# Splitting four numerators of a recurrence between three engines, and three reorderings, in a gated attention-and-FFN kernel

### Which function is being tuned?

```python
# x, ctx: (8, 512, 1024) f32;  w1: (4096, 1024);  w2: (1024, 4096)
def wkv(time_decay, time_first, k, v):            # per batch and channel, over 512 steps
    w = -exp(time_decay); u = time_first
    def step((aa, bb, pp), (kt, vt)):             # in max-shifted form
        y_t = (e^{pp} aa + e^{u+kt} vt) / (e^{pp} bb + e^{u+kt})
        aa, bb = decayed aa + e^{kt} vt, decayed bb + e^{kt}
def dyn_quant_linear(x, w, b):                    # one scale for all of x, one per row of w
    qx, sx = quant_per_tensor(x); qw, sw = quant_per_channel(w)
    return matmul(qx, qw.T) * (sx * sw) + b
x = x + tanh(g_xattn) * wkv(time_decay, time_first, layernorm(x), ctx)
x = x + tanh(g_ffn) * dyn_quant_linear(gelu(dyn_quant_linear(layernorm(x), w1, b1)), w2, b2)
```

### What was edited?

In four of the eight channel tiles (0, 2, 5, 7) the numerator no longer comes from the DVE instruction: ACT scales the transposed e^k v by e^u into a tile `NUM`, and POOL adds the scanned state to it. In these tiles DVE scans the denominator first, has a one-column copy of its own for each of the two, and its instruction covers the denominator alone. The scanned states get two buffers. The negative mean of the second layer norm goes from DVE to POOL (sums) and ACT (scale), and one of the four maxima one tile later. Between the recurrence and the FFN the last y product comes after three of the four turns of w1, 44 matmuls stand in for 30, and the fourth transpose of x's first tile comes before the first half of the first product. In the second product's first block ACT copies U2 before it scales parts 4 and 5 of the next block, and DVE rounds the first four parts of the next block before it forms the operand HS4.

```diff
-        STATE = words(12288, 2 * T).rearrange("p (a s) -> p a s", a=2)
+        STATE = [words(at, n).rearrange("p (a s) -> p a s", a=2)[:, :, 0:T] for at, n in ((12800, 1024), (12288, 2048))]
+        NUM = words(15872, T)
...
+        BY_POOL = (0, 2, 5, 7)
...
+        def split_before(n_batch, s):
+
+            return len(BY_POOL) * n_batch + sum(k < s for k in BY_POOL)
...
-        X2_MAX = {4: (0,), 5: (1,), 7: (2, 3)}
+        X2_MAX = {4: (0,), 6: (1,), 7: (2, 3)}
         AHEAD = 2
-        WARM_X = 30
+        WARM_X = 44
...
+                def add_state(b, s):
+
+                    pool.wait_ge(scans, 3 * (NC * b + s) + 3)
+                    pool.wait_ge(num_act, split_before(b, s) + 1)
+                    ge(pool, y_T, NC * b + s - 1)
+                    nc.gpsimd.tensor_tensor(ND[s % 2][:, 0, :], NUM, STATE[s % 2][:, 0, :], ALU.add
+                                            ).then_inc(num_pool, 1)
+
+                def x2_mean(b):
+                    pool.wait_ge(x2_ready, X2_PER * (b + 1))
+                    link(nc.gpsimd.tensor_tensor(acc[:, :, 0:2], acc[:, :, 0:2], acc[:, :, 2:4], ALU.add))
+                    nc.gpsimd.tensor_tensor(x2s[:, :], acc[:, :, 0], acc[:, :, 1], ALU.add).then_inc(sum_ready, 1)
...
                     for s in range(NC):
+                        if s in BY_POOL:
+                            add_state(b, s)
                         if s < 2:
                             ekv(b, gen, par, 1, (2 * s, 2 * s + 1))
+                        if s == 3 and not first:
+                            x2_mean(b - 1)
...
+                def x2_mean(b):
+                    act.wait_ge(sum_ready, b + 1)
+                    apart()
+                    nc.scalar.activation(nm2[:, bass.ds(NT * b, NT)], x2s[:, :], ACT.Identity, scale=-1.0 / D
+                                         ).then_inc(nm2_ready, 1)
...
+                def scale_num(b, s):
+
+                    n = NC * b + s
+                    act.wait_ge(kv_T, n + 1)
+                    ge(act, num_pool, split_before(b, s))
+                    nc.scalar.activation(NUM, bank(2 * (s % 2)), ACT.Identity, scale=eu[:, s:s + 1]
+                                         ).then_inc(num_act, 1)
+
                 def batch(b, gen_next, par, first, last):
                     for s in range(NC):
+                        if s < NC - 1:
+                            if s + 1 in BY_POOL:
+                                scale_num(b, s + 1)
+                        elif not last and 0 in BY_POOL:
+                            scale_num(b + 1, 0)
                         reciprocal(NC * b + s, s)
...
                     copy_e5(B)
+                    if first:
+                        copy_u2(B)
                     if more:
                         scale_h(B + 1, (4, 5))
-                    copy_u2(B)
+                    if not first:
+                        copy_u2(B)
...
-                def scan(n, s):
+                def scan_one(state, kv, s, a):
+                    nc.vector.tensor_tensor_scan(out=state[:, a, 1:T], data0=dec[:, s:s + 1].to_broadcast([P, T - 1]),
+                                                 data1=kv[:, a, 0:T - 1], initial=0.0, op0=ALU.mult, op1=ALU.add
+                                                 ).then_inc(scans, 1)
+
+                def scan(b, n, s):
...
-                    nc.vector.tensor_copy(STATE[:, :, 0:1], kv[:, :, 0:1]).then_inc(scans, 1)
...
+                    if s - 2 in BY_POOL:
+                        dve.wait_ge(num_pool, split_before(b, s - 2) + 1)
+                    elif s < 2 and s + NC - 2 in BY_POOL:
+                        ge(dve, num_pool, split_before(b - 1, s + NC - 2) + 1)
+                    if s in BY_POOL:
+                        nc.vector.tensor_copy(state[:, 1, 0:1], kv[:, 1, 0:1])
+                        scan_one(state, kv, s, 1)
+                        dve.wait_ge(num_act, split_before(b, s) + 1)
+                        nc.vector.tensor_copy(state[:, 0, 0:1], kv[:, 0, 0:1]).then_inc(scans, 1)
+                        scan_one(state, kv, s, 0)
+                    else:
+                        nc.vector.tensor_copy(state[:, :, 0:1], kv[:, :, 0:1]).then_inc(scans, 1)
+                        for a in range(2):
+                            scan_one(state, kv, s, a)
+                    part = slice(1 if s in BY_POOL else 0, 2)
+                    dve.wait_ge(scans, 3 * n + (2 if s in BY_POOL else 3))
                     ge(dve, y_T, n - 1)
-                    nc.vector.scalar_tensor_tensor(out=ND[s % 2], in0=kv, scalar=eu[:, s:s + 1],
-                                                   in1=STATE[:, :, 0:T], op0=ALU.mult, op1=ALU.add
+                    nc.vector.scalar_tensor_tensor(out=ND[s % 2][:, part, :], in0=kv[:, part, :], scalar=eu[:, s:s + 1],
+                                                   in1=state[:, part, :], op0=ALU.mult, op1=ALU.add
                                                    ).then_inc(nd_ready, 1)
...
-                        if s == 2 and not first:
-                            x2_mean(b - 1)
...
-                own(nc.vector.memset(STATE[:, :, :], 0.0))
...
                 evict_w1a(0)
                 evict_w1a(1)
+                evict_w1a(2)
                 x2_mean(LAST)
-                evict_w1a(2)
                 evict_w1a(3)
...
-                    if more:
+                    if more and not first:
                         round_h(B + 1, 0, nx)
...
                         for q8 in (1, 2, 3):
-                            round_h(B + 1, q8, nx)
+                            if not first:
+                                round_h(B + 1, q8, nx)
...
                     dve.wait_ge(hs_ready, 4)
+                    for q8 in range(4):
+                        round_h(1, q8, 1)
                     for half in range(2):
                         nc.vector.tensor_tensor(HS4[0][:, c[half], :], HA2[0][:, 0, c[half], :], HS2[0][:, c[half], :],
...
                 batch(LAST, 1, False, True)
-                y_product(LAST, NC * NB - 1, NC - 1)
                 pe.wait_ge(nd_ready, NC * NB)
                 for i in range(G0):
+                    if i == G0 - 1:
+                        y_product(LAST, NC * NB - 1, NC - 1)
                     pe.wait_ge(w1a_b, i + 1)
...
                 pe.wait_ge(x2_max, NTT)
-                for t in range(3):
+                for t in range(NT):
                     xq_transpose(0, t)
                 first_half(0)
-                xq_transpose(0, 3)
```

More of the change, by code:

```diff
@@ L112, in flamingo_wkv_ffn @@
         EK = [words(8192 + i * 2048, 2048).rearrange("p (t c) -> p t c", t=NT) for i in range(2)]
-        STATE = words(12288, 2 * T).rearrange("p (a s) -> p a s", a=2)
-        ND = [words(13312 + i * 1024, 1024).rearrange("p (a s) -> p a s", a=2) for i in range(2)]
-        TGI = words(15360, P)
+        STATE = [words(at, n).rearrange("p (a s) -> p a s", a=2)[:, :, 0:T] for at, n in ((12800, 1024), (12288, 2048))]
+        ND = [words(13824 + i * 1024, 1024).rearrange("p (a s) -> p a s", a=2) for i in range(2)]
+        NUM = words(15872, T)
+        TGI = sb("tgi", [P, P], F32)[:, :]
         SQ = [words(E_W + i * D, D) for i in range(2)]
@@ L230, in flamingo_wkv_ffn @@
         nm2_ready, tgi_ok = sem("nm2_ready"), sem("tgi_ok")
+        num_act, num_pool, sum_ready = sem("num_act"), sem("num_pool"), sem("sum_ready")
         kv_T, scans, nd_ready, recip, y_ready, y_T, x2_ready = (
@@ L573, in x_coefs @@
                     nc.gpsimd.tensor_scalar(kb[:, c], kb[:, c], -1.0, -SHIFT, ALU.mult, ALU.add).then_inc(x_coef, 1)
-                POOL_LINKS = 6
+                POOL_LINKS = 7
+                def add_state(b, s):
[8 more added lines that the diff above has]
+                    nc.gpsimd.tensor_tensor(x2s[:, :], acc[:, :, 0], acc[:, :, 1], ALU.add).then_inc(sum_ready, 1)
                 def ekv(b, gen, par, hf, tiles):
@@ L582, in ekv, with divide, batch @@
                         nc.gpsimd.tensor_tensor(v, v, EK[hf][:, t, :], ALU.mult).then_inc(ekv_ready, 1)
-                def divide(n, s):
+                def divide(b, n, s):
                     pool.wait_ge(recip, n + 1)
+                    if s in BY_POOL:
+                        pool.wait_ge(num_pool, split_before(b, s) + 1)
                     nd = ND[s % 2]
                     nc.gpsimd.tensor_tensor(nd[:, 0, :], nd[:, 0, :], nd[:, 1, :], ALU.mult).then_inc(y_ready, 1)
-                def batch(b, gen, gen_next, par, last):
+                def batch(b, gen, gen_next, par, first, last):
                     for s in range(NC):
+                        if s in BY_POOL:
+                            add_state(b, s)
                         if s < 2:
                             ekv(b, gen, par, 1, (2 * s, 2 * s + 1))
+                        if s == 3 and not first:
+                            x2_mean(b - 1)
                         if s == 3 and not last:
@@ L596, in batch @@
```

(31 more changed lines are left out.)

### Where does the old version spend its time?

The page is one execution under the profiler, slowest core; times in us unless marked ns, Lnnn a source line. Parts: engine busy times, 40 slices in busy tenths (PEclk is TensorE's granted clock), DMA queues, the critical chain, the costliest instruction groups (busy, mean ns, idle before and its releaser), DMA issues.

```text
span 1201.2 us, 18223 instructions
## 1 busy us (share of the span) xinstructions
PE 1085.3 (90%) x5415; PEld 594.4 (49%) x5415; DVE 931.5 (78%) x1189; ACT 628.2 (52%) x944; POOL 402.3 (33%) x357
## 2 busy tenths in 40 slices
PE   3777777766779999999999999998999999999998
PEld 2766666656555444444444444433444444444443
DVE  6999999999878667564646464898888788878883
ACT  5788888886678433333333333354454445444530
POOL 2655556554401232423222332601321122112311
PEclk9888888998789999999999999999999999999999
DMA  7343535433118999898899889995877777777752
GB/s 280 141 166 116 210 144 205 169 121 131 70 44 225 282 302 336 257 287 236 278 261 279 274 248 288 276 305 199 291 243 249 257 284 248 258 249 283 254 192 105
DMA packets 196099, 271.54 MB, mean 226 GB/s; under 512 B 82992, under 2 KB 148576, under 8 KB 194272
## 3 DMA queue, kind: packets, MB, share of 16 engines
q1 hardware_dynamic: 196064, 271.12, 68.5%
HBM read 151.54 MB, written 100.66 MB: 210 GB/s over the span
## 4 chain that ended last, share of the span: by engine, by line
PE 69%; DVE 11%; issue 9%; ACT 5%; POOL 3%; DMA 2%; SPq 1%; ACTq 0%; DVEq 0%; POOLq 0%
PE psum L1542 28%; PE psum L1573 27%; DVE arena L947 4%; PE psum L1586 4%; PE psum L1492 4%; DVE arena L952 3%; PE psum L1418 2%; PE psum L1441 1%; DMA arena<-arena 1%; ACT arena L751 1%; ACT arena L744 1%; POOL arena L587 1%; POOL arena L582 1%; PE psum L1501 1%; PE psum L1445 1%
## 5 line engine op out<-in xcount | busy, mean ns | idle before, releaser
L1542 PE MATMUL psum<-arena 128*128 128x512 bf16 x1776 | 383.6, 379 | 0.0
L1573 PE MATMUL psum<-arena 128*128 128x512 f16 x1520 | 332.5, 380 | 4.6 <-ACT arena L908 4.6
L1542 PEld LDWEIGHTS psum<-arena 128*128 128x128 bf16 x1776 | 173.8, 98 | 209.3
L870 ACT ACTIVATE arena<-psum,cols,sc 128x1024 f32<-128x1024 f32 x111 | 133.7, 1204 | 252.3 <-PE psum L1542 246.5
L1573 PEld LDWEIGHTS psum<-arena 128*128 128x128 f16 x1520 | 149.0, 98 | 185.5 <-ACT arena L908 5.1
L1204 DVE TENSOR_REDUCE hmax<-arena 128x1024 f32 (+1 forms) x111 | 134.5, 1218 | 135.8 <-ACT arena L870 135.4
L891 ACT ACTIVATE arena<-arena,one 128x1024 f32<-128x1024 f32 x125 | 152.7, 1237 | 85.5 <-DMA arena<-h_spill 82.9
L676 POOL TENSOR_TENSOR arena<-arena 128x1024 f32<-128x1024 f32 x32 | 83.7, 2624 | 301.4 <-DMA arena<-x_spill 280.5
L947 DVE TENSOR_TENSOR_SCAN arena<-dec,psum 128x511 f32<-128x511 f32 x128 | 148.3, 1200 | 0.3 <-issue 0.3
L1286 DVE TENSOR_SCALAR arena<-arena 128x1024 f16<-128x1024 f32 x128 | 115.8, 909 | 41.7 <-ACT arena L891 41.6
L1418 PE MATMUL psum<-identf,arena 128*128 128x128 f32 x505 | 82.1, 316 | 48.6 <-DVE arena L952 27.7
(11 more groups left out here) (150 smaller groups left out, 1184.2 us busy)
## 6 DMA issues: line engine op xcount, KB each, us to landing
arena<-h_spill SPq DMA_DIRECT2D x128, 512.0 KB, 4.5
h_spill<-arena SPq DMA_DIRECT2D x112, 512.0 KB, 4.4
arena<-in_L_ffn_w_dram SPq DMA_DIRECT2D x36, 512.0 KB, 4.8
arena<-in_ctx_dram SPq DMA_DIRECT2D x16, 1024.0 KB, 11.2
x_spill<-arena SPq DMA_DIRECT2D x8, 2048.0 KB, 6.6
arena<-x_spill SPq DMA_DIRECT2D x32, 512.0 KB, 5.5
out_dram<-arena SPq DMA_DIRECT2D x32, 512.0 KB, 2.8
arena<-in_x_dram SPq DMA_DIRECT2D x7, 2048.0 KB, 8.0
```

The costliest lines, as they stand in the source:

```text
L870: nc.scalar.activation(HST[slot].rearrange("p (a s) -> p a s", a=2), psum[:, 2 * (slot % 2):2 * (slot % 2) + 2, :], ACT.Gelu, scale=sc1[:, ...
L1542: last = nc.tensor.matmul(bank(2 * (slot % 2) + h), W1S[jj][:, c, :], xqT(2 * tg_ + h)[:, c, :], start=(c == 0), stop=(c == NC - 1))
L1573: last = nc.tensor.matmul(bank(k), lhs[:, i, :], rhs[:, i, :], start=(i == 0 and not onto), stop=(i == KH - 1), skip_group_check=onto)
```

### How fast was the old version?

| | before |
|---|---|
| time, median of 3 runs | 1203.16 us |
| profiled execution, its own time | 1203.02 us |
| its span in the trace | 1201.2 us |
| PE busy | 1085.3 us (90%) |
| DVE busy | 931.5 us (78%) |
| ACT busy | 628.2 us (52%) |
| POOL busy | 402.3 us (33%) |
| chain that ended last | PE 69%, DVE 11%, issue 9%, ACT 5%, POOL 3%, DMA 2% |

### Faster or slower?

New time over old: 0.9888, so faster.

The kernel after takes 1189.05 us (median of 4 runs, 1188.33 to 1191.41) against 1202.99 us for the kernel before beside it: 13.9 us less, a ratio of 0.9888 with a 95% interval of 0.9874 to 0.9902. The forecast was 1187 us, between 1180 and 1197. The profiled execution took 1189.30 us, its span is 1187.5 us.

What follows compares the result with a forecast made beforehand. Vector engine bounds the recurrence, TensorE's slow first half the FFN's start, the wait for ScalarE's copy the second product's first block; 12 + 3 + 2.6, about 17 us: 1186 us. Predicted 1187 us, 8 in 10 between 1180 and 1197.

Steps and rivals of the forecast that it cites:

- the three terms: Gains predicted for the recurrence (12 us), ahead of the FFN (3 us) and the second product's first block (2.6 us).
- The recurrence: Recurrence: split numerators and moved mean save 2.3 us per batch, 1.5 after waits, 12 us over eight batches.
- The halved instruction of DVE: Recurrence: the numerator-and-denominator instruction, cut to 512 elements in four tiles of eight, takes 0.70 us instead of 1.284.
- the scaling by ACT: Recurrence: work added to ScalarE for the split numerators, 4 x 0.60 us per batch.
- The extra one-column copy: Recurrence: one more one-column copy and the scans' lost overlap cost about 0.12 us, against 0.58 saved.
- The move of the second layer norm's mean: Recurrence: moving the mean frees its small vector-engine instructions and their wait, 0.5 us per batch.
- That ACT would be full and some of the gain lost to waits: Recurrence: ScalarE becomes as full as the vector engine; waits between them leave 1.5 of 2.3 us per batch.
- the forecast's other side: Recurrence: over-full ScalarE stalls the vector engine, 0.8 us on each of 32 tiles, kernel near 1211 us; slower given 0.03.
- The gate: Ahead of the FFN: longer warm-up gives most of 2.5 us, earlier transpose and last y product about 0.5: 3 us.
- The first block of the second product: Second product's first block: ScalarE's copy comes sooner, the vector sum's end stays at 827.8; 2.6 us gained, not 4.6.
- The first two steps: Second product's first block: with the copy sooner, two products end near 825.1; the third waits for the sum until 827.8.
- are bound by TensorE and keep that: Second product: blocks after the first are bound by TensorE and so keep the 2.6 us gained.

### Why was the prediction right, and where a term was wrong?

The main cause is the split of four numerators in eight: with it alone undone the kernel took 0.9968 of the time before instead of 0.9888, so it brings 9.6 of about 13.5 us. The forecast of 16 us less was right in direction and close in size (13.9 us less); the three terms that it was added up from (12, 3 and 2.6 us) fared differently. By the lead over the kernel before, read at four points of the traces, the recurrence gave 13.2 us and the gate between recurrence and FFN 3.7, and then 2.1 were lost at the end of the first product and 1.1 in the second: 13.6 where the terms make 17.6. That the total came out near is in part luck, as the first two terms made good 1.9 of the 5.8 us by which the rest fell short.

**The recurrence, put at 12 us (1.5 a batch): right.** A batch went from 36.65 to 35.20 us, 1.45 less, and the last y product started 13.2 us earlier. The halved instruction of DVE (VectorE) was put at 0.70 us and took 0.731; the scaling by ACT (ScalarE) was put at 0.60 and took 0.687. DVE's instruction became 0.553 us shorter, from 1.284. The Trainium skill's "VectorE: DVE Perf Modes", in its section on the TRN2 errata, gives an operation from PSUM a fixed part and one cycle per element at 0.96 GHz, from which 512 elements fewer would save an estimated 0.533 us. The trace, with 0.553, agrees. The extra one-column copy, for which 0.12 us was taken off together with lost overlap of the scans, cost nothing to be seen: from that copy to the start of the instruction a split tile took 2.38 us (170.63 to 173.01) and an unsplit one 2.41 (165.36 to 167.77). The move of the second layer norm's mean was put at 0.5 us a batch; with the split undone a batch was 0.25 shorter than before, and that is all that the mean, the later maximum and the second buffer bring together.

**That ACT would be full and some of the gain lost to waits: right, and this is the limit.** Before, ACT idled 23.6 of 190 us ahead of the Ln that begins its reciprocal; after, 0.8. Scaled to a batch from those 190 us, an estimate, DVE's work fell by 2.0 us (35.8 to 33.8) and its idle time rose by 0.55 (0.87 to 1.42): the forecast had 2.3 saved and 0.8 lost. With six tiles split the batch took 37.12 us and the kernel 1205.6, more than before any split, with DVE waiting 11.4 us in 190 for y products. That is the forecast's other side, an over-full ACT that stalls DVE; it came at six tiles, not at four. The Trainium skill's "Perfetto Trace Analysis", section "Optimizing Scalar/DVE Operations", says that where DVE is saturated, moving work to ScalarE or GpSimd may make sense. The runs agree for four tiles and show the bound at six.

**The gate, put at 3 us: right in size by the trace.** From the last y product to the second half of the first FFN product's first tile it went from 27.80 to 24.11 us, 3.7 less, and the first half fell from 6.17 to 3.66 us. With the old order and 30 warm-up matmuls put back the first half took 4.88 us and the second began 2.73 us later. By that kernel's time alone the gate is not settled: it took 1.1 us more, with intervals that overlap. The 44 matmuls are too many here: they ran until 322.67 us, and the first transposes began 2.97 us after the last of the row scales' instructions had begun, against 1.91 before.

**The first block of the second product, put at 2.6 us: wrong; no gain is left.** The forecast was that ACT's copy of U2 (an intermediate sum of the block) comes sooner, that TensorE then waits only for a vector sum before the block's last 16 matmuls, and that the blocks after it "are bound by TensorE and keep that". The first two steps held: the wait for the copy went from 4.58 to 0.69 us, and the last 16 matmuls began when the sum ended, 29.2 us after the reduction that gives the hidden values' scale, where 31.6 were needed before. What was gained there, 2.4 us, was lost again, and 1.1 us more, in two ways. First, the clock: after the 4.58 us wait before, 48 matmuls took 12.22 us, 1.7 more than the 10.53 of 48 at the full clock, and the forecast counted these 1.7 as gained; but after the new wait of 2.25 us the 16 matmuls took 5.31 us instead of 3.62, so the 1.7 were paid again. Second, the next block: it took 25.99 us instead of 24.17, as TensorE waited 1.65 us in it for the same copy, which ACT made behind parts that it had waited for from memory. Only from the third block on is "bound by TensorE" true, with 317.7 us to the second of the last block's products in all eight kernels traced. A second block longer by over 1 us goes with DVE's early rounding of the next block's parts: four of the five kernels with it had one, and none of the three without. By what chain the rounding brings it stays open. With the whole change of the first block put back the kernel was no slower (0.9868 of the time before, against 0.9888), and with the early copy alone or the early rounding alone it was at 0.9858 and 0.9855. From the reduction to the second of the last block's seven products all eight took 376.3 to 378.1 us.

**Not foreseen: 2.1 us at the end of the first product.** There the kernel after held a lead of 16.85 us and came out with 14.71. ACT waited there for stores of the product to land: 5.50 us before the last of its full-width activations, 3.61 in the kernel before. From the start of the last group of matmuls to the reduction it took 6.2 to 9.3 us in eight profiled executions whose code there is the same, and it follows that wait: 6.2 and 6.4 us where ACT waited 2.4 and 2.3, 8.9 to 9.3 where it waited 4.7 to 5.5. Why the stores land later in some stays open. It is not how early the group begins: in four of the kernels it began between 774.4 and 774.9 us and took 6.2, 6.4, 8.9 and 9.1. It may be a spread between executions, as runs of one kernel differ by 1.7 to 4.4 us; one profile of each kernel can't tell.

### What carries over to other kernels?

Work taken off a full engine is worth what the next-fullest engine can take. Read the idle time ahead of that engine's instruction on the same loop and stop when it is used up: here 23.6 us in 190, of which 22 scalings of 0.69 took 15.1 and, by estimate, the 1.45 us that each batch became shorter the rest. The next step turned 13.5 us gained into 4 us lost. A wait removed from one block of a pipeline that loads its operands from memory counts only if the block after it keeps its pace; compare that block's length before and after. After a wait that was only shortened, read the granted clock before counting the gain: what a low clock cost behind the old wait may be paid again behind the new one.

### What did the runs show of the hardware?

Behind some of its waits TensorE ran for a while at a lower granted clock, and that cost time on top of the wait: 5.31 us for 16 matmuls instead of 3.62 behind a wait of 2.25. In the kernel after, windows of the warm-up's first part, the second product's first matmuls after 3.11 us of idling, the first block's last product after 2.25 us, and the product after that (window and its length; then busy us of PE, weight loads, DVE, ACT and POOL; TensorE's granted clock, DMA share, GB/s):

```profile
311.00:315.40 4.40, 4.40 (x11) 1.64 (x11) 4.14 (x4) 3.56 (x7) 0.00 (x0) 0.50 1.01 402
...
786.80:789.60 2.80, 2.76 (x7) 1.03 (x8) 2.63 (x5) 2.80 (x4) 0.00 (x0) 0.50 0.95 353
...
813.20:817.20 4.00, 3.98 (x11) 1.52 (x12) 3.97 (x6) 0.00 (x0) 0.88 (x1) 0.58 0.31 93
818.40:822.00 3.60, 3.60 (x18) 1.63 (x17) 3.60 (x7) 0.00 (x0) 0.00 (x0) 1.00 0.27 107
```

0.50 is the lower of the two levels, 1.2 GHz, and 1.00 the upper, 2.4 GHz. It isn't certain after such a wait: with the split undone TensorE waited 2.68 us at the same place for the same sum, and the 16 matmuls took 3.63 us, at a granted clock of 1.00:

```profile
820.50:824.00 3.50, 3.50 (x17) 1.61 (x18) 3.50 (x5) 0.00 (x0) 0.83 (x1) 1.00 0.25 54
```

So the same product cost 1.7 us more in one execution than in the other. In six profiled executions with such a wait there (2.05 to 2.90 us) the 16 matmuls took 5.17 to 5.32 us in five and 3.63 in this one.

DVE's 128x1024 instructions on SBUF took longer while POOL (GpSimd) ran its additions of 128x1024 f32 values in SBUF. With the early copy alone, one that forms an f16 operand took 2.84 us beside the two additions (5.11 us together); in the kernel after, in whose first block it came ahead of them, it took 0.68. A sum of DVE's that reads PSUM took 0.69 us beside an addition there.
